# DLRM tower: the layer-0 field copies, the embedding transposes and their rearrangement moved to other steps

**Profile.** One profiled execution on the slowest core, in us unless ns is written; L12 is line 12 of the kernel. 1 busy time (PEld: TensorE's weight loads), 2 busy tenths in 40 slices (PEclk: granted clock), 3 DMA queues, 4 the chain that ended last, 5 costly groups with the idle time before them and its releaser, 6 DMA issues.

```text
span 2938.1 us, 26498 instructions
## 1 busy us (share of the span) xinstructions
PE 2488.2 (85%) x8848; PEld 1652.4 (56%) x8848; DVE 2331.4 (79%) x1747; ACT 1430.9 (49%) x1689; POOL 2053.8 (70%) x1812
## 2 busy tenths in 40 slices
PE   0587979889797997979899797897979979798998
PEld 0354656556565665656566465564646656565665
DVE  1487979789787987979789697887969877797896
ACT  0254545455444554545455454554545454454554
POOL 6377859587685867859587685766858667595555
PEclk9999989999898999989999898998989989899998
DMA  3777787777776787787787688777787786877771
GB/s 101 205 181 189 182 200 182 192 186 187 184 174 185 184 187 194 183 199 182 196 194 178 172 194 187 175 172 178 182 195 180 190 185 154 201 181 195 193 172 36
DMA packets 120042, 527.94 MB, mean 180 GB/s; under 512 B 21312, under 2 KB 47056, under 8 KB 79392
## 3 DMA queue, kind: packets, MB, share of 16 engines
q1 hardware_dynamic: 99904, 521.08, 71.8%
q0 software_dynamic: 19968, 5.15, 2.1%
q10 hardware_dynamic: 32, 0.01, 0.0%
HBM read 518.29 MB, written 57.68 MB: 196 GB/s over the span
## 4 chain that ended last, share of the span: by engine, by line
PE 47%; DMA 19%; DVE 10%; POOL 9%; issue 7%; SPq 6%; ACT 2%; POOLq 0%; DVEq 0%; ACTq 0%
PE z L628 16%; PE z L644 10%; PE z L637 9%; PE z L638 9%; DMA x_rep<-rows_dram 8%; DMA xs<-copies 7%; DVE prod L533 5%; POOL low L345 5%; SPq L249 4%; DVE low L549 3%; POOL emb L332 3%; DMA scratch<-x_t 3%; DVE pp L541 2%; ACT high L466 1%; PE side L609 1%
## 5 line engine op out<-in xcount | busy, mean ns | idle before, releaser
L345 POOL TENSOR_TENSOR low<-prod,high 128x512 fp32r<-128x512 f32 x1024 | 1297.3, 1291 | 688.1 <-ACT high L466 672.9
L549 DVE TENSOR_TENSOR low<-pp,high 128x1024 fp32r<-128x1024 f32 x512 | 623.4, 1218 | 234.0 <-ACT high L470 233.6
L470 ACT ACTIVATE high<-pp 128x1024 fp32r<-128x1024 f32 x512 | 525.5, 1026 | 490.4 <-DVE pp L541 487.3
L466 ACT ACTIVATE high<-prod 128x1024 fp32r<-128x1024 f32 x512 | 542.6, 1060 | 367.6 <-DVE prod L533 349.4
L332 POOL DMA_INDIRECT emb<-in_tbl,ids_sb x624 | 595.8, 955 | 169.9 <-issue 141.2
L637 PE MATMUL z<-high,w2h 128*128 128x512 f32 x1024 | 520.8, 509 | 183.5 <-ACT high L466 183.5
L533 DVE TENSOR_TENSOR prod<-xa,y 128x1536 f32<-128x1536 f32 x256 | 447.7, 1749 | 100.6 <-PE z L628 86.9
L637 PE MATMUL z<-high,w1h 128*128 128x512 f32 x1024 | 520.7, 508 | 0.0
L533 DVE TENSOR_TENSOR prod<-xs,y 128x1536 f32<-128x1536 f32 x256 | 447.4, 1748 | 40.1 <-DMA xs<-copies 34.4
L628 PE MATMUL z<-prod,w0f 128*128 128x512 f32 x896 | 403.2, 596 | 40.4 <-DVE prod L533 40.4
L638 PE MATMUL z<-high,w2l 128*128 128x512 f32 x1024 | 418.3, 408 | 0.0
(11 more groups left out here) (44 smaller groups left out, 1911.8 us busy)
## 6 DMA issues: line engine op xcount, KB each, us to landing
xa<-copies SPq DMA_DIRECT2D x128, 1280.0 KB, 18.0
xs<-copies SPq DMA_DIRECT2D x128, 1280.0 KB, 11.0
x_rot<-rows_dram SPq DMA_DIRECT2D x64, 1638.0 KB
copies<-scratch SPq DMA_DIRECT2D x128, 320.0 KB
x_rep<-rows_dram SPq DMA_DIRECT2D x64, 234.0 KB
emb<-in_tbl,ids_sb POOLq DMA_INDIRECT x624
rows_dram<-scratch SPq DMA_DIRECT2D x16, 480.0 KB, 4.4
scratch<-x_t SPq DMA_DIRECT2D x16, 256.0 KB, 5.0
```

Of the source, the lines that this page charges most:

```text
L345: ins = nc.gpsimd.tensor_tensor(low[:, k % RING_L, i], prod[:, k % RING_S, nf + i], high[:, k % RING_H, i].bitcast(FP32), ALU.subtract)
L466: nc.scalar.activation(high[:, k % RING_H, 0:np_], prod[:, k % RING_S, nf:nf + np_], ACT.Copy).then_inc(high_p, 1)
L470: nc.scalar.activation(high[:, k % RING_H, np_:np_ + nd], pp[:, 0:nd], ACT.Copy).then_inc(high_d, 1)
L549: nc.vector.tensor_tensor(low[:, k % RING_L, np_:np_ + nd], pp[:, 0:nd], high[:, k % RING_H, np_:np_ + nd].bitcast(FP32), ALU.subtract).th ...
```

**Timings so far.**

- median of 3 runs: 2944.17 us (2936.23 to 2944.31)
- the profiled execution: 2939.91 us
- its span in the profile: 2938.1 us
- mean granted TensorE clock: 0.936 of full speed
- busy, share of the span: PE, DVE, POOL, ACT: 85%, 79%, 70%, 49%
- moved by DMA: 527.94 MB, mean 180 GB/s
- 16 DMA engines' time in packets of q1, the queue of SyncE's transfers: 71.8%

**Task.**

```python
B, F0, D = 2048, 39, 16                       # W0 (39,39,128), W1 and W2 (39,64,128)
e = jnp.stack([tbl_f[ids[:, f]] for f in range(39)], axis=1)
x0 = xk = e
for idx, (W, b) in enumerate(params):
    z = jnp.einsum('bhd,bkd,hks->bsd', x0, xk, W) + b[None, :, None]
    z = jax.nn.relu(z)
    if idx != n_layers - 1:
        half = z.shape[1] // 2
        xk = z[:, :half, :]
        direct.append(z[:, half:, :])
    else:
        direct.append(z)
logit = jnp.sum(jnp.concatenate(direct, axis=1), axis=-1)
h = jnp.concatenate([logit, dense_ctx], axis=1)
h = jnp.maximum(h @ W_top1 + b_top1, 0.0)
h = jnp.maximum(h @ W_top2 + b_top2, 0.0)
y = h @ W_top3
```

**Change tried.**

- ScalarE's copy of `x_rep` to `x0` for slot g+1 is made at step 9 of slot g, where it was made at step 4.
- From block 2 on, block n's transposes come at steps 44n-25 and 44n-22 of the program (before: 44n-15 and 44n-13), so its scratch writes are issued in slot 4n-2 ahead of that slot's `xs` loads, and its reordering and copies at the end of SyncE's turn for that slot.
- The lookups of block n (n > 2) begin at step 44n-62 and end by 44n-29 (before: 44n-52 to 44n-18). The load of the ids of block n+1 stays at the end of SyncE's turn for slot 4n-2, now behind the copies' issue.
- The first block's `x_rep` and `x_rot` are loaded straight from `scratch`, `x_rot` in seven transfers issued by SyncE and ScalarE, ahead of the copies; each quarter of a block has a semaphore of its own for its copies.
- The MLP's later parts move to other steps.

```diff
@@ -36,7 +36,7 @@
 
 HIDDEN_AT = {0: LAST[0] + 3, 1: LAST[1] + 2, 2: None}
 DIRECT_AT = {0: LAST[0] + 4, 1: LAST[1] + 2, 2: LAST[2] + 3}
-XR0_AT = LAST[0] + 2
+XR0_AT = STEPS - 2
 ADD_AT = {"01": LAST[1] + 4, "2": LAST[2] + 4}
 
 
@@ -45,10 +45,9 @@
 X_REST = F0 * D - 128 * (X_BLOCKS - 1)
 X_WRITES = 4
 COPIES = 8
-X_AT = (-2 * STEPS + 7, -2 * STEPS + 9)
-TOP_AT = (5 * STEPS + 2, 5 * STEPS + 5, 5 * STEPS + 8, 6 * STEPS + 1, 6 * STEPS + 4)
+TOP_AT = (5 * STEPS + 2, 5 * STEPS + 5, 6 * STEPS + 3, 6 * STEPS + 6, 6 * STEPS + 9)
 SIDE_LAG = 2
-END = SLOTS * STEPS + 3 * STEPS
+END = SLOTS * STEPS + 4 * STEPS
 
 SPLIT = {n: [first + nf + i for layer, first, nf, np_, nd in sorted(CHUNKS) if layer == n for i in range(np_ + nd)]
          for n in range(3)}
@@ -99,7 +98,14 @@
     return sum(has_chunk(s) for s in range(t + 1) if s % STEPS in LAST.values()) - 1
 
 
-SIDES = sorted([(4 * STEPS * n + at, "x", n, i) for n in range(BT) for i, at in enumerate(X_AT) if n > 0]
+
+def x_steps(n):
+
+    first = 4 * STEPS * n - 2 * STEPS
+    return (first + 7, first + 10) if n == 1 else (first - 3, first)
+
+
+SIDES = sorted([(at, "x", n, i) for n in range(1, BT) for i, at in enumerate(x_steps(n))]
                + [(4 * STEPS * n + at, "top", n, i) for n in range(BT) for i, at in enumerate(TOP_AT)])
 SIDE_OF = {s[0]: (place + 3, *s[1:]) for place, s in enumerate(SIDES)}
 assert len(SIDE_OF) == len(SIDES)
@@ -112,8 +118,7 @@
 
 
 def lookup_steps(n):
-    begin, end = 4 * STEPS * n + X_AT[1] - 4 * STEPS + 5, 4 * STEPS * n + X_AT[0] - 3
-    begin = max(begin, 2)
+    begin, end = x_steps(n - 1)[1] + 4 if n > 1 else 2, x_steps(n)[0] - 4
     return [begin + f * (end - begin) // F0 for f in range(F0)]
 
 
@@ -198,7 +203,7 @@
         low_weights = sem("low_weights")
         x_out = sem("x_out")
         rows_out = sem("rows_out")
-        copies_out = sem("copies_out")
+        copies_out = [sem(f"copies_out{q}") for q in range(DQ)]
         rep_in = sem("rep_in")
         rot_in = sem("rot_in")
         xa_in = [[sem(f"xa_in{b}{c}") for c in range(2)] for b in range(2)]
@@ -223,6 +228,15 @@
 
         block = ctx.enter_context(nc.Block())
 
+        def first_rot(queue, tiles):
+
+            queue.wait_ge(x_out, 16 * X_WRITES)
+            rows = scratch[0]
+            for t in tiles:
+                windows = bass.AP(tensor=rows.tensor, offset=rows.offset + t * D * 128,
+                                  ap=[[D * 128, F0], [T0 * D * 128, 3], [1, C]])
+                queue.dma_start(x_rot[0:3 * F0, t], windows).then_inc(rot_in, 16)
+
         def x_tiles(g, c):
             return xs[:, 5 * c - 10:5 * c - 5] if c > 1 else xa[:, g % 2, 5 * c:5 * c + 5]
 
@@ -238,28 +252,33 @@
                 sp.dma_start(twice, x_t[:, 0:2]).then_inc(x_out, 16)
                 sp.dma_start(to[F0 * D + 256:X_ROWS * D], x_t[0:(X_ROWS - F0) * D - 256, 2]).then_inc(x_out, 16)
 
-            def copy_rows(n):
+            def by_block(n):
+                return scratch[n].rearrange("(r q e) s -> r q (e s)", q=DQ, e=DQ)
+
+            def order_rows(n):
                 sp.wait_ge(x_out, (n + 1) * 16 * X_WRITES)
-                rows = scratch[n].rearrange("(r q e) s -> r q (e s)", q=DQ, e=DQ)
-                sp.dma_start(rows_dram[n].rearrange("q r c -> r q c"), rows).then_inc(rows_out, 16)
-                for q in range(DQ):
-                    for a in range(2):
-                        half = rows[a * T12:(a + 1) * T12, q].unsqueeze(0).to_broadcast([COPIES, T12, C])
-                        to = copies[n, q, a * COPIES:(a + 1) * COPIES].rearrange("k (t c) -> k t c", c=C)
-                        sp.dma_start(to, half).then_inc(copies_out, 16)
+                sp.dma_start(rows_dram[n].rearrange("q r c -> r q c"), by_block(n)).then_inc(rows_out, 16)
+
+            def copy_rows(n, q):
+                for a in range(2):
+                    half = by_block(n)[a * T12:(a + 1) * T12, q].unsqueeze(0).to_broadcast([COPIES, T12, C])
+                    to = copies[n, q, a * COPIES:(a + 1) * COPIES].rearrange("k (t c) -> k t c", c=C)
+                    sp.dma_start(to, half).then_inc(copies_out[q], 16)
 
             def load_rep(g):
                 if g > 0:
                     sp.wait_ge(x0_ready, g)
-                if g % 4 == 0:
-                    sp.wait_ge(rows_out, (g // 4 + 1) * 16)
-                rows = rows_dram[g // 4, g % 4, 0:F0].unsqueeze(1).to_broadcast([F0, 3, C])
-                sp.dma_start(x_rep[0:3 * F0], rows).then_inc(rep_in, 16)
+                if g == 0:
+                    rows = by_block(0)[0:F0, 0]
+                else:
+                    if g % 4 == 0 or g == 1:
+                        sp.wait_ge(rows_out, (g // 4 + 1) * 16)
+                    rows = rows_dram[g // 4, g % 4, 0:F0]
+                sp.dma_start(x_rep[0:3 * F0], rows.unsqueeze(1).to_broadcast([F0, 3, C])).then_inc(rep_in, 16)
 
             def load_rot(g):
 
-                if g > 0:
-                    sp.wait_ge(mult_s, chunks((g - 1) * STEPS + LAST[0]))
+                sp.wait_ge(mult_s, chunks((g - 1) * STEPS + LAST[0]))
                 rows = rows_dram[g // 4, g % 4]
                 windows = bass.AP(tensor=rows.tensor, offset=rows.offset, ap=[[C, F0], [T0 * C, 3], [1, T0 * C]])
                 sp.dma_start(x_rot[0:3 * F0], windows).then_inc(rot_in, 16)
@@ -272,8 +291,8 @@
                     sp.wait_ge(mult_s, chunks(t))
                     if CHUNKS[t % STEPS][4]:
                         sp.wait_ge(mult_d, d_chunks(t))
-                if g % 4 == 0 and c == 0:
-                    sp.wait_ge(copies_out, (g // 4 + 1) * 16 * 2 * DQ)
+                if c == 0:
+                    sp.wait_ge(copies_out[g % 4], (g // 4 + 1) * 16 * 2)
                 rows = copies[g // 4, g % 4, :, 5 * c * C:5 * (c + 1) * C]
                 sp.dma_start(x_tiles(g, c), rows.unsqueeze(1).to_broadcast([2 * COPIES, HALF // COPIES, 5 * C])
                              ).then_inc(xs_in[c - 2] if c > 1 else xa_in[g % 2][c], 16)
@@ -300,19 +319,28 @@
             load_ids(1)
             sp.wait_ge(pads, 1)
             x_to_scratch(0)
-            copy_rows(0)
+            sp.wait_ge(x_out, 16 * X_WRITES)
             load_rep(0)
-            load_rot(0)
-            load_x(0, 0)
-            load_x(0, 1)
+            first_rot(sp, range(T0 // 2))
+            copy_rows(0, 0)
+            order_rows(0)
+            for c in range(2):
+                load_x(0, c)
+            for q in range(1, DQ):
+                copy_rows(0, q)
             for g in range(SLOTS):
+
+                if g == 3:
+                    order_rows(1)
+                    for q in range(DQ):
+                        copy_rows(1, q)
                 if g % 4 == 3:
                     load_dense(g // 4)
                 if g + 1 < SLOTS:
-                    if (g + 1) % 4 == 0:
-                        copy_rows((g + 1) // 4)
                     load_rep(g + 1)
                     load_rot(g + 1)
+                if g % 4 == 2 and 2 < g and g + 2 < SLOTS:
+                    x_to_scratch((g + 2) // 4)
                 load_x(g, 2)
                 load_x(g, 3)
                 if g + 1 < SLOTS:
@@ -321,9 +349,15 @@
                     load_x(g + 1, 0)
                     load_x(g + 1, 1)
                 if g % 4 == 2 and g + 2 < SLOTS:
-                    x_to_scratch((g + 2) // 4)
-                    if (g + 2) // 4 + 1 < BT:
-                        load_ids((g + 2) // 4 + 1)
+                    n = (g + 2) // 4
+                    if n == 1:
+                        x_to_scratch(1)
+                    else:
+                        order_rows(n)
+                        for q in range(DQ):
+                            copy_rows(n, q)
+                    if n + 1 < BT:
+                        load_ids(n + 1)
             sp.wait_ge(y_free, 16 * BT)
 
         @block.gpsimd
@@ -481,6 +515,7 @@
             act.wait_ge(pads, 1)
             x_side(0, 0, 1)
             x_side(0, 1, 2)
+            first_rot(act, range(T0 // 2, T0))
             copy_x0(0)
             for t in range(END):
                 now = layer_at(t, HIDDEN_AT)
@@ -515,7 +550,7 @@
                 g, k = column(t), chunks(t) - 1
                 if layer == 0:
                     if t % STEPS == 0:
-                        dve.wait_ge(rot_in, (g + 1) * 16)
+                        dve.wait_ge(rot_in, (g + T0) * 16)
                         dve.wait_ge(x0_ready, g + 1)
                 else:
                     c = first // 5
```

**Outcome.** New time over old: 1.136, so slower.

The changed kernel takes 3339.1 us (median of 4 runs, 3333.84 to 3342.07) beside 2940.2 us of the kernel before (median of 4 runs): 1.136 times, 95% interval 1.133 to 1.138. The forecast was 3310 us in a range of 3100 to 3400. The profiled execution has a span of 3340.3 us.

What follows compares the result with a forecast made beforehand. TensorE was taken to bound most of each block, with waits at block boundaries. From 2944 us, less 218 and 15, plus 611 for the new wait, came 3322 us; 3310 was taken, range 3100 to 3400.

Steps and rivals of the forecast that it cites:

- The new wait: At step 4 of slot 4n-2 GpSimd waits for late-issued ids, stalling TensorE some 47 us, 13 times: 611 us added.
- How the wait is made up: GpSimd ready about 535 us, tile loads issued from 538 take about 22 us, reordering and copies some 24; ids land near 584.
- The removed boundary wait: At block boundaries ScalarE's wait for field rows, idling VectorE 14.5 us, should vanish at 15 boundaries: 218 us saved.
- the forecast's other side: Ids arrive before GpSimd needs them, so only the removed waits count: about 2711 us; chance of faster by over 0.3% 0.07.
- The start: The first block's shorter path to its field tiles may give back another 15 us, an estimate.

**Why the prediction was right.**

The main cause: once a block, from the ids of block 3 on, GpSimd waits 46 us for a 19.5 KB load of ids that SyncE issues too late in its turn, behind 5.1 MB of tile loads and eight copies. TensorE gets no remainders in that time and stands still for 45 us. With that load alone moved to just behind the scratch writes (the transposed block's way to DRAM, issued ahead of the tile loads) the kernel took 2890 us instead of 3339.

- **The new wait: right in place, count and size.** The forecast was 13 waits, 47 us each, 611 us in all, derived from two positions: the lookups begin at step 4 of slot 4n-2, and the load is issued in a turn that waits for VectorE's product of step 6 of the same slot. Measured were 13 waits of 46.2 us, 600 us. TensorE's waits for GpSimd's remainders in layer 2 grew from 83 to 678 us, by 595.
- **How the wait is made up: right in sum, partly by luck.** The forecast let GpSimd be ready 3 us ahead of the first tile load's issue and put 22 us on the tile loads and 24 us on reordering and copies. With the ids' load issued ahead of the reordering and copies but behind the tile loads, the wait was 31 us: some 4 us until the first issue (4.3 in the wait shown) and 27 us for the tile loads and the ids behind them. The reordering and copies are the other 15 us. So one part was 5 us too small and the other 9 us too large, and the errors cancel for the most part. The 24 us were read from 565.5 to 591.4 us in the kernel before, which is 25.9 us and has the field rows' own load in it. The copies' issue took 22.8 us after the change, where it took 8.3 us before it. The Trainium skill, "DMA: Bandwidth & Descriptors", section "Queues, rings and completion order", says that each DMA engine consumes the descriptors of a ring in order; the traces agree as far as they show it, since the ids landed 11.3 us after their issue behind the copies, 20.7 us after it behind the tile loads, and 6.8 us after it behind the scratch writes (medians).
- **The removed boundary wait: right here, wrong as a gain of its own.** The forecast took off 15 x 14.5 = 218 us. VectorE's waits for ScalarE did fall by 231 us, but the new wait paid for that: while the engines stood still, the queue emptied (the DMA engines moved 227 GB/s between 600 and 610 us and 2 GB/s between 640 and 650). Without the new wait, with the ids loaded early, the boundary's 10.9 us came back as a wait for the `xs` tiles, 223 us in all, 26 of them at the start. So the forecast's other side, "about 2711 us if the ids arrive in time", fails by 179 us: 2890 us was measured.
- **The step behind that error** is that one wait was taken for the whole cost of the boundary. Ahead of the field rows and the `xs` loads stands the same block of copies, so both are late together. The later copy to `x0` alone made the kernel before 0.3% slower; taken back in the kernel with early ids, it changed nothing that can be measured (2887 against 2890 us). What the boundary costs is mostly the copies' place in the queue: with half of them issued a turn later the kernel took 2770 us, with those of blocks 2 to 15 left out (one run, its outputs not the reference's) 2736 us. So the copies are 154 of the 179 us, and 21 of the other 25 are the start's (15 forecast and not gained, 6 lost).
- **The start: no gain was seen.** 15 us were forecast from the direct loads of the first block's tiles. The first `x_rot` does come sooner: VectorE waits 53.7 us for it instead of 69.5. But then it waits 24.5 us for the first `xs`, behind the first block's copies, and begins the second slot at 133.6 us (132.0 before the change) and the second block at 275.1 us (267.3 before). So the second block begins 8 us later than before (6 us in the run without the later copies), though the first tiles come sooner; what takes the rest of that time stays open.

The sum came out 17 us under the median, close to right because the large term was, and the large term in part because two errors in it cancelled. TensorE's idle time tells the same: 595 us more for the remainders in layer 2, 61 us more for those in layer 1, 184 us less for ScalarE (the boundary wait, as TensorE sees it), and 48 us less for the products of layer 0 (16) and the transposes (32), with small rows 422 us more in all; less 20 us of busy time, that is the 402 us between the two spans.

**What to carry to other kernels.**

When a consumer is moved earlier, look up where the transfer that feeds it is issued: a small load at the end of one engine's program order inherits the waits of its whole turn and the contents of the queue. And when a wait behind a block of transfers is taken away, ask which load behind the same block is next; such a gain exists only once the block itself has moved or been split.

**What the runs showed of the hardware.**

- In these runs SyncE's issue itself grew long when much had just been issued. Eight copies took 8.29 us to issue in the kernel before, where the last tile loads had been issued over 20 us ahead of them, and 22.75 us in the changed kernel, with 5.1 MB of tile loads issued in the 7 us ahead of them. Over all 128 copies the median issue grew from 0.76 to 1.81 us. The chain of the changed kernel shows single issues of 5.17 and 8.39 us:

```profile
600.53 5.17 SPq L266
605.71 0.04 issue
605.75 8.39 SPq L266
```

- TensorE's granted clock fell in the wait shown here. TensorE's last matmul ended at 591.7 us; the clock was 1.00 from 590 to 592, 0.96 from 592 to 594 and 0.50 from 594 on. TensorE started again at 636.7 us, and the clock was 0.50 until 640, 0.59 from 640 to 642 and 1.00 from 642. The stretches of one wait (us, then busy time of PE, PEld, DVE, ACT and POOL with instructions, granted clock, DMA share, GB/s):

```profile
600.00:610.00 10.00, 0.00 (x0) 0.00 (x0) 0.00 (x0) 0.00 (x0) 0.00 (x0) 0.50 1.03 227
630.00:640.00 10.00, 3.29 (x7) 2.15 (x7) 1.08 (x1) 0.00 (x0) 5.36 (x5) 0.50 0.15 52
640.00:650.00 10.00, 10.00 (x41) 7.37 (x40) 8.67 (x7) 4.43 (x5) 9.47 (x9) 0.92 0.02 2
```

It stood at half (1.2 of 2.4 GHz) for most of the time in which TensorE did nothing, and for its first matmuls after that. The mean clock of the run is 0.887 against 0.936, but TensorE's busy time did not grow (2468 and 2488 us), so the lower mean is mostly that of time in which nothing ran.
